# Shared expert's block moved inside the group, in two banks of its own, in a mixture-of-experts layer

## The edit

The shared expert's block is taken out of the list of 16 blocks. Its gate goes to the `in` bank and its up to the `back` bank, it has a third buffer of `th` and of `a` and a fifth one of `h`, and the routed blocks turn through four buffers of `h` where all blocks had three. Its steps stand inside the group: `gu16` after block 9 on TensorE, `th16` in block 10 on ScalarE, `a16` and `b16` at the end of block 10 on VectorE, `d16` in block 12. The routing steps of blocks 10 to 14 are spread anew over blocks 11 to 14, and `wt` stands in block 15.

```diff
-        th = m.sb("d_th", [P, 2, BANK])
-        a = m.sb("d_a", [P, 2, BANK])
+        th = m.sb("d_th", [P, 3, BANK])
+        a = m.sb("d_a", [P, 3, BANK])
-        h = m.sb("d_h", [P, 3, BANK])
+        h = m.sb("d_h", [P, 5, BANK])
...
-        PE = Steps(m.sem("d_pe"), blocks(lambda b: [f"gu{b}"] + ([f"wb{b}"] if b < SH else []) + [f"d{(b - 2) % NB}"]
-                                         + {3: ["back"], 5: ["x"], 6: ["logits"], 16: ["wt"]}.get(b, [])))
-        SC = Steps(m.sem("d_act"), blocks(lambda b: [f"th{b}"] + ([f"wb{b}"] if b < SH else [])
-                                          + {1: ["ev"], 5: ["xin", "x"], 6: ["logits"], 16: ["wt"]}.get(b, [])))
+        PE = Steps(m.sem("d_pe"), blocks(lambda b: [f"gu{b}", f"wb{b}", f"d{(b - 2) % SH}"]
+                                         + {3: ["back"], 5: ["x"], 6: ["logits"], 9: [f"gu{SH}"], 12: [f"d{SH}"],
+                                            15: ["wt"]}.get(b, [])))
+        SC = Steps(m.sem("d_act"), blocks(lambda b: [f"th{b}", f"wb{b}"]
+                                          + {1: ["ev"], 5: ["xin", "x"], 6: ["logits"], 10: [f"th{SH}"],
+                                             15: ["wt"]}.get(b, [])))
-                 9: ["gs", "gt", "eq", "eqtri"], 10: ["beat", "rank", "gm", "masked"], 11: ["go_top8", "top8"],
-                 12: ["go_left", "left", "picked"], 13: ["w", "wsum", "wsum_eps", "wrec", "wts"],
-                 14: ["w1", "rest1", "w2", "rest2", "w3"]}
-        VE = Steps(m.sem("d_dve"), blocks(lambda b: [f"a{b}", f"b{b}"] + ROUTE.get(b, [])))
+                 9: ["gs", "gt", "eq", "eqtri"], 11: ["beat", "rank", "gm", "masked", "go_top8", "top8"],
+                 12: ["go_left", "left", "picked", "w", "wsum"], 13: ["wsum_eps", "wrec", "wts", "w1", "rest1"],
+                 14: ["w2", "rest2", "w3"]}
+        VE = Steps(m.sem("d_dve"), blocks(lambda b: [f"a{b}", f"b{b}"] + ROUTE.get(b, [])
+                                          + ([f"a{SH}", f"b{SH}"] if b == 10 else [])))
...
+        def gate_bank(b):
+            return banks["in"][:, :] if b == SH else banks["g"][:, b % 2, :]
+
+        def up_bank(b):
+            return banks["back"][:, :] if b == SH else banks["u"][:, b % 2, :]
+
+        def h_slot(b):
+            return h[:, 4, :] if b == SH else h[:, b % 4, :]
...
-                pe.wait_ge(VE.sem, VE.at(f"b{b - 2}", it) if b >= 2 else VE.at(f"b{SH - b}", it - 1))
+                if b == SH:
+                    pe.wait_ge(SC.sem, SC.at("logits", it))
+                    pe.wait_ge(VE.sem, VE.at("y", it))
+                else:
+                    pe.wait_ge(VE.sem, VE.at(f"b{b - 2}", it) if b >= 2 else VE.at(f"b{SH - 2 + b}", it - 1))
```

More of the change, by code:

```diff
@@ L1545, in blocks @@
             names = []
-            for b in range(NB):
+            for b in range(SH):
                 names += at(b)
             return names
-        PE = Steps(m.sem("d_pe"), blocks(lambda b: [f"gu{b}"] + ([f"wb{b}"] if b < SH else []) + [f"d{(b - 2) % NB}"]
-                                         + {3: ["back"], 5: ["x"], 6: ["logits"], 16: ["wt"]}.get(b, [])))
-        SC = Steps(m.sem("d_act"), blocks(lambda b: [f"th{b}"] + ([f"wb{b}"] if b < SH else [])
-                                          + {1: ["ev"], 5: ["xin", "x"], 6: ["logits"], 16: ["wt"]}.get(b, [])))
@@ L1554, in __init__, with half @@
-        ROUTE = {0: ["stats"], 1: ["go", "aggr"], 3: ["norm"], 4: ["y"], 7: ["sc", "choice"], 8: ["go_top", "top"],
-                 9: ["gs", "gt", "eq", "eqtri"], 10: ["beat", "rank", "gm", "masked"], 11: ["go_top8", "top8"],
-                 12: ["go_left", "left", "picked"], 13: ["w", "wsum", "wsum_eps", "wrec", "wts"],
-                 14: ["w1", "rest1", "w2", "rest2", "w3"]}
-        VE = Steps(m.sem("d_dve"), blocks(lambda b: [f"a{b}", f"b{b}"] + ROUTE.get(b, [])))
+        def half(b):
+            return 2 if b == SH else b % 2
@@ L1559, in __init__ @@
         PO = Steps(m.sem("d_pool"), ["c0", "c1", "c2", "r1", "r2"] + [f"c{b}" for b in range(3, SH)])
-        LATE = (f"d{NB - 2}", f"d{NB - 1}", "ev", "back", "y")
+        LATE = (f"d{SH - 2}", f"d{SH - 1}", "ev", "back", "y")
         EARLY = ["x", "xin", "logits", "wt", "r1", "r2"] + [n for b in ROUTE for n in ROUTE[b] if n != "y"]
@@ L1582, in gate_up @@
                     pe.wait_ge(SC.sem, SC.at("x", it - 1))
-                pe.wait_ge(VE.sem, VE.at(f"b{b - 2}", it) if b >= 2 else VE.at(f"b{SH - b}", it - 1))
+                if b == SH:
[3 more added lines that the diff above has]
+                    pe.wait_ge(VE.sem, VE.at(f"b{b - 2}", it) if b >= 2 else VE.at(f"b{SH - 2 + b}", it - 1))
                 gate, up = (GATE + b, UP + b) if b < SH else (SHARED, SHARED + 1)
-                pe.matmul(banks["g"][:, b % 2, :], g["wT"][:, gate, :], xT[:, it, :], start=True, stop=True)
-                return pe.matmul(banks["u"][:, b % 2, :], g["wT"][:, up, :], xT[:, it, :], start=True, stop=True)
+                pe.matmul(gate_bank(b), g["wT"][:, gate, :], xT[:, it, :], start=True, stop=True)
+                return pe.matmul(up_bank(b), g["wT"][:, up, :], xT[:, it, :], start=True, stop=True)
             def spread(b):
@@ L1595, in down @@
             def down(b):
-                late = b >= NB - 2
+                late = b in (SH - 2, SH - 1)
                 when = it - 1 if late else it
@@ L1604, in down @@
                 k = DOWN + b if b < SH else SHARED_DOWN
-                return pe.matmul(banks["y"][:, :], g["wT"][:, k, :], h[:, b % 3, :], start=(b == 0),
-                                 stop=(b == SH))
+                return pe.matmul(banks["y"][:, :], g["wT"][:, k, :], h_slot(b), start=(b == 0),
+                                 stop=(b == SH - 1))
             for n in names:
@@ L1650, in on_scalar @@
                     act.wait_ge(PE.sem, PE.at(f"gu{b}", it))
-                    act.wait_ge(VE.sem, VE.at(f"a{b - 2}", it) if b >= 2 else VE.at(f"a{SH - b}", it - 1))
-                    ins = act.activation(th[:, b % 2, :], banks["g"][:, b % 2, :], ACT.Tanh, scale=0.5)
+                    if b == SH:
+                        act.wait_ge(VE.sem, VE.at(f"a{SH}", it - 1))
+                    else:
+                        act.wait_ge(VE.sem, VE.at(f"a{b - 2}", it) if b >= 2 else VE.at(f"a{SH - 2 + b}", it - 1))
+                    ins = act.activation(th[:, half(b), :], gate_bank(b), ACT.Tanh, scale=0.5)
                 elif n[:2] == "wb":
@@ L1671, in on_scalar @@
                 else:
-                    act.wait_ge(PE.sem, PE.at(f"d{SH}", it))
+                    act.wait_ge(PE.sem, PE.at(f"d{SH - 1}", it))
                     act.wait_ge(PE.sem, PE.at("back", it - 1))
@@ L1680, in gate @@
                 dve.wait_ge(SC.sem, SC.at(f"th{b}", it))
-                dve.wait_ge(PO.sem, PO.at(f"c{b - 2}", it) if b >= 2 else PO.at(f"c{SH - 2 + b}", it - 1))
-                return dve.scalar_tensor_tensor(a[:, b % 2, :], th[:, b % 2, :], 1.0, banks["g"][:, b % 2, :],
+                if b < SH:
+                    dve.wait_ge(PO.sem, PO.at(f"c{b - 2}", it) if b >= 2 else PO.at(f"c{SH - 2 + b}", it - 1))
+                return dve.scalar_tensor_tensor(a[:, half(b), :], th[:, half(b), :], 1.0, gate_bank(b),
                                                 ALU.add, ALU.mult)
@@ L1688, in times_up @@
                 if b == SH:
-                    dve.wait_ge(PE.sem, PE.at(f"d{SH - 3}", it))
-                    dst = h[:, b % 3, :]
-                else:
-                    dst = a[:, b % 2, :]
-                return dve.scalar_tensor_tensor(dst, a[:, b % 2, :], 0.5, banks["u"][:, b % 2, :],
+                    dve.wait_ge(PE.sem, PE.at(f"d{SH}", it - 1))
+                    dst = h_slot(b)
+                else:
+                    dst = a[:, half(b), :]
+                return dve.scalar_tensor_tensor(dst, a[:, half(b), :], 0.5, up_bank(b),
                                                 ALU.mult, ALU.mult)
@@ L1827, in on_gpsimd @@
                     pool.wait_ge(SC.sem, SC.at(f"wb{b}", it))
-                    if b < 2:
-                        pool.wait_ge(PE.sem, PE.at(f"d{NB - 2 + b}", it))
-                    else:
-                        pool.wait_ge(PE.sem, PE.at(f"d{b - 3}", it) if b > 2 else PE.at(f"d{SH - 2}", it - 1))
-                    ins = pool.tensor_tensor(h[:, b % 3, :], a[:, b % 2, :], wb[:, b % 2, :], ALU.mult)
+                    if b < 4:
+                        pool.wait_ge(PE.sem, PE.at(f"d{SH - 4 + b}", it if b >= 2 else it - 1))
+                    else:
+                        pool.wait_ge(PE.sem, PE.at(f"d{b - 4}", it))
+                    ins = pool.tensor_tensor(h_slot(b), a[:, b % 2, :], wb[:, b % 2, :], ALU.mult)
                 ins.then_inc(PO.sem, 1)
```

## The computation

```python
topk_idx, topk_w = _gate(x, gate_w, gate_bias)      # sigmoid scores, 2 of 4 groups, top 8, weights
g = einsum('th,eih->eti', x, expert_gate)
u = einsum('th,eih->eti', x, expert_up)
outs = einsum('eti,ehi->eth', silu(g) * u, expert_down)
final = sum over the 8 chosen experts of topk_w * outs
shared = down(silu(x @ shared_gate.T) * (x @ shared_up.T))
x = x + tanh(g_ffn[1]) * (final + shared)            # x on the right is layer-normed inside the layer
```

## The kernel as it stood

| what | value |
|---|---|
| median of the runs | 1646.28 us |
| profiled execution: time, span | 1647.67 us, 1646.1 us |
| last expert layer in the span | about 1227 to 1640 us |
| busy from 1300 to 1600 us (three windows of 100 us): TensorE | 96.96, 96.96, 96.95 us |
| the same, VectorE | 75.30, 74.11, 71.06 us |
| the same, ScalarE | 39.71, 39.24, 40.68 us |
| the same, GpSimd | 41.96, 42.04, 41.93 us |
| granted TensorE clock in these windows | 1.00 |
| one `c` product on GpSimd, mean | 1275 ns |

### One profiled run, no edit

How to read it: one execution, slowest core, us unless ns; L and a number is a source line. 1 busy time by engine, 2 the same in 40 slices (tenths; PEclk the granted TensorE clock), 3 DMA queues, 4 the chain that set the end, 5 groups by cost and what they waited for, 6 DMA issues and landing times. The chain is left out here.

```text
span 1646.1 us, 47952 instructions
## 1 busy us (share of the span) xinstructions
PE 1489.6 (90%) x15296; PEld 1083.0 (66%) x15297; DVE 1203.6 (73%) x2929; ACT 886.5 (54%) x1911; POOL 748.9 (45%) x956
## 2 busy tenths in 40 slices
PE   2999999999999983799579999999959999999997
PEld 1788788778878863799558778777734444444443
DVE  5788888888888873574158888887847668776673
ACT  1676776677676652455336666666524443444432
POOL 4134434433443444122377777777504344344443
PEclk9999999999999987899889999999979999999999
DMA  8600000000000034566300000000000000000000
GB/s 211 186 15 13 18 14 13 16 16 13 13 19 13 13 97 136 148 187 194 97 27 23 22 26 23 22 26 21 13 1 1 7 7 0 6 6 6 6 7 7
DMA packets 83526, 69.36 MB, mean 42 GB/s; under 512 B 17122, under 2 KB 72786, under 8 KB 83346
## 3 DMA queue, kind: packets, MB, share of 16 engines
q1 hardware_dynamic: 65794, 36.54, 8.1%
q0 software_dynamic: 12416, 30.17, 5.9%
q10 hardware_dynamic: 5264, 2.01, 0.4%
HBM read 41.41 MB, written 27.26 MB: 42 GB/s over the span
## 5 line engine op out<-in xcount | busy, mean ns | idle before, releaser
L1832 POOL TENSOR_TENSOR d_h<-d_a,d_wb 128x512 f32<-128x512 f32 x128 | 163.2, 1275 | 259.4 <-DVE d_a L1693 97.3
L1652 ACT ACTIVATE d_th<-d_g_bank 128x512 f32<-128x512 f32 x136 | 81.2, 597 | 235.6 <-PE d_u_bank L1586 228.9
L1682 DVE SCALAR_TENSOR_TENSOR d_a<-d_th,d_g_bank 128x512 f32<-128x512 f32 x136 | 93.2, 685 | 104.3 <-ACT d_th L1652 101.1
L1441 POOL DMA_INDIRECT c_fetched<-expert_outputs,c_out_rows x128 | 139.7, 1091 | 42.5 <-issue 41.5
L456 POOL DMA_INDIRECT expert_tokens<-r_kept,r_rows x128 | 130.9, 1023 | 53.0 <-issue 45.3
L1585 PE MATMUL d_g_bank<-d_xT,wT 128*128 (+1 forms) x272 | 141.5, 602 | 13.9 <-DVE d_h L1693 10.3
L1605 PE MATMUL d_y_bank<-d_h,wT 128*128 128x512 f32 x272 | 139.2, 592 | 0.8 <-PEq L68 0.5
L1586 PE MATMUL d_u_bank<-d_xT,wT 128*128 (+1 forms) x272 | 139.8, 596 | 0.0
L850 POOL TENSOR_TENSOR a_tmp<-a_mv,eps 128x1 f32<-128x1 f32 x32 | 14.5, 453 | 250.1 <-DVE a_mv L827 243.2
L670 PE MATMUL a_ring<-b_values,a_kvT 128*128 128x512 f32 x256 | 127.4, 607 | 0.8 <-PEq L68 0.6
L698 PE MATMUL a_ring<-a_kvT,b_values 128*128 128x256 f32 x512 | 118.4, 385 | 2.0 <-ACTq L68 1.0
(11 more groups left out here) (256 smaller groups left out, 3777.3 us busy)
## 6 DMA issues: line engine op xcount, KB each, us to landing
b_rows<-expert_tokens SPq DMA_DIRECT2D x192, 64.0 KB, 2.0
expert_outputs<-b_y POOLq DMA_DIRECT2D x48, 256.0 KB, 2.9
b_values<-in_L_ffn_values_dram SPq DMA_DIRECT2D x8, 512.0 KB, 5.8
ctx_sb<-in_ctx_dram SPq DMA_DIRECT2D x4, 512.0 KB, 7.8
x_sb<-in_x_dram SPq DMA_DIRECT2D x4, 512.0 KB, 7.8
expert_tokens<-r_kept,r_rows POOLq DMA_INDIRECT x128
c_fetched<-expert_outputs,c_out_rows POOLq DMA_INDIRECT x128, 2.6
out_dram<-x_sb SPq DMA_DIRECT2D x8, 256.0 KB, 2.3
```

What stands on the lines that cost most here:

```text
L1441: pool.indirect_dma_start(fetched[:, j, :], None, g["ys"], bass.IndirectOffsetOnAxis(rows_u[:, j:j + 1], 0), bounds_check=SLOTS0 * P - 1). ...
L1652: ins = act.activation(th[:, b % 2, :], banks["g"][:, b % 2, :], ACT.Tanh, scale=0.5)
L1682: return dve.scalar_tensor_tensor(a[:, b % 2, :], th[:, b % 2, :], 1.0, banks["g"][:, b % 2, :], ALU.add, ALU.mult)
L1832: ins = pool.tensor_tensor(h[:, b % 3, :], a[:, b % 2, :], wb[:, b % 2, :], ALU.mult)
```

## Forecast, written ahead of the run

TensorE was taken to bound the last expert layer; 2 us for seven later group starts and about 1 us at the end gave 1646.3 + 3 = 1649.3 us, between 1641 and 1654 us (faster 0.25, same 0.33, slower 0.42).

## Timing with the edit

The edit cost 0.62% of the run time.

The changed kernel takes 1657.11 us (median of 5 runs, 1654.99 to 1658.55) against 1645.37 us for the kernel before in the same rounds; the ratio, taken over the runs, is 1.0062, 95% interval 1.0048 to 1.0076 (the two medians alone give 1.0071). The profiled execution took 1655.62 us, with a span of 1654.0 us.

What follows compares the result with a forecast made beforehand.

Steps and rivals of the forecast that it cites:

- TensorE bounds the layer: Last expert layer: TensorE is busy 97 of 100 us, so it sets the time; its work stays the same.
- one regular gap of 1.52 us: Before block 0 of a group, waiting for `b16`: seven gaps, 10.6 us in all, and the change takes that wait away.
- The prediction's way to the other side: `w3` ready before TensorE comes to `wt`: seven gaps close, 10.6 us less 1 us at the end, 1636.7 us; faster 0.25.
- `w3` comes later by 1.4 us: On VectorE, `a16` and `b16` stand in front of `w3`, twice 0.69 us, 1.4 us.
- by 1.3 us, in which VectorE idles until block 10: `gu16`, about 1.72 us of TensorE, delays block 10; `a10` moves from 1414.17 to 1415.47, and VectorE idles 1.3 us.
- the new split changes `w3` by tenths only: Routing on VectorE: some tenths allowed for its new split, `w3` ending near 1432.0 instead of 1429.38.
- block 0 starts 0.3 us later: Group start on TensorE: the gate of block 0 starts about 0.3 us after the old 1432.30; 7 x 0.3 = 2 us lost.
- the end takes about 1 us more: Layer end: the last block is now routed, its GpSimd product (1.28 us) before the last down matmul; about 1 us more.

## Looking back

### Why the prediction named the wait and missed the time

What the change did is settled. Before, block 0 of each group of 512 tokens waited 1.52 us on TensorE for the shared expert's last product, since both used the same PSUM banks. The change gives the shared expert's block banks of its own and puts it inside the group. In its place TensorE now waits for `w3`, the last step of the next group's routing on VectorE, before it can turn the routing weights (`wt`) and start the next group, and this wait is longer: 1.90 us. With the routing laid out one block earlier and all else as in the change, the wait is gone and the kernel takes 1636.83 us, 0.9931 of the kernel before. So the loss is the lateness of `w3`: with `w3` in time the same change is worth 10.5 us (1636.83 against 1647.32). On one chip the loss is 9.0 us (1655.02 against 1646.00): 6.0 us stay when the gap is filled with useless matmuls, and 3.0 us go, which are falls of TensorE's clock behind the gap. (In an earlier timing on another chip the kernel with the filled gap was 3.8 us above the kernel before, 1651.10 against 1647.32, so the 6.0 us are uncertain by about 2 us; the rows of the first profile of the changed kernel give 5.6.)

Point by point:

- That TensorE bounds the layer and has one regular gap of 1.52 us, 10.6 us in seven boundaries: right (10.3 us in the profile, as the first gap is 1.14 us). The kernel with the earlier routing has no gap, TensorE is busy 100.00 of 100 us, and a group takes 49.35 instead of 51.08 us. The prediction's way to the other side, `w3` in time, was priced at 9.6 us less than before; that kernel took 10.5 us less.
- That `w3` comes later by 1.4 us, since the shared expert's two products stand in front of it, and by 1.3 us, in which VectorE idles until block 10: right. The products take 0.68 and 0.69 us, and the idle time is 1.26 us.
- That the new split changes `w3` by tenths only, to about 1432.0 on the scale of the old group: too early by 0.4 us. It came at 1432.40. With the old split put back (the routing steps in the blocks in which they stood before) the wait falls from 1.90 to 1.51 us and the kernel takes 1649.46 us, a ratio of 1.0009 with an interval that holds 1. Single rows show part of the reason: three kinds of small steps of this chain on VectorE (a cast, a step with a constant, a step with two inputs in SBUF) stand, when they start beside a GpSimd product, until that product has ended. In the new split the step that makes the weights is held (1.33 us instead of 0.29); in the old one a small step two ahead of it was (0.97 us instead of 0.16). That is 0.2 of the 0.4 us; the rest was not traced to single rows. One of the three casts is held in either split, the second in the old and the last in the new (1.17 us in both), so it makes no difference between the two, but it is on the path: moving one GpSimd product behind the last cast brings that cast back to 0.23 us and the kernel to 1645.93 us.
- That block 0 starts 0.3 us later: this is the term that was mis-sized. It starts 0.82 us later in a group of the loop. Of the difference, 0.27 us is in the end of `wt`, through the later `w3`, and 0.25 us is a gap between `wt` and the gate that the sum did not have. It stands at the five boundaries at which the loop over the groups goes round, in all the kernels in which `wt` waits there; it is absent where the loop is entered or left, and in the kernel in which `wt` does not wait. So it goes with the turn of the loop behind a wait; its cause was not isolated. Over seven boundaries the late starts are 5.0 us, not 2.
- Left out of the sum altogether: TensorE's clock. The prediction took a gap of TensorE to cost its own length. Behind two of seven gaps the granted clock was 0.50, and the next block took 1.7 us longer: 3.4 us. Why these two and not the other four of the same length is open. The gap of 1.52 us before the change had no such fall in the profile, nor had gaps of 1.5 us in the kernel with the old split, so the rows of the old gaps could not show it. At the start of the layer the old profile does show the lower level: the granted clock is 0.50 from 1226 to 1230 us, and the first gate matmul, behind an idle time of 2.92 us, takes 2.05 us instead of 1.12. The Trainium skill, "TensorE: Matmul & The Clock Gate", in its "Part 1: The HAM clock gate", describes a clock of two levels, 2.4 GHz when busy and 1.2 GHz after idling. The trace agrees, with a granted clock of 0.50 and an up matmul of 1.92 us behind the fourth gap, and 1.00 and 1.02 us in the same place one group earlier. That would have been a reason to price a longer gap with more than its length.
- That the end takes about 1 us more: 0.6 us.

The path was right and the sign with it, but the sum of 3 us was about a third of the measured 10 us (1.0062), and the range ended at 1654 us.

The Trainium skill, "SBUF — State Buffer", section "Who interferes with whom", says that VectorE in its two-port modes contends with GpSimd for a shared pair of ports, which the one that issues first holds for its whole instruction while the other blocks, and that a VectorE instruction with two inputs in SBUF contends with a GpSimd instruction that reads SBUF. The rows agree: the cast takes 1.17 us behind the start of a product and 0.23 us without it, and the step with two inputs in SBUF 1.33 against 0.29 us. The rows of the kernel before held this too, so it could have been carried to the new order of steps before the run:

```profile
1427.35 1.35 POOL L1832 TENSOR_TENSOR d_h<-d_a,d_wb 128x512 f32<-128x512 f32 x1 [2.12 <-DVE d_w L1794]
...
1427.61 1.18 DVE L1798 CAST d_w<-d_wrest 128x128 bf16<-128x128 f32 x1
```

### What to carry to other kernels

When a wait is taken away, ask which wait ends next in the same place: here a chain on VectorE ended 1.0 us before TensorE came to ask for it, and the change itself put 2.7 us into that chain. A step that the next stage waits for should not start beside a GpSimd product that it has to sit out; one changed wait on the other side brought 0.9 us a group. And a longer gap on TensorE may cost more than its length, since the clock can fall behind it.

### What the runs showed of the hardware that had not been expected

- Waits of TensorE of 1.88 to 1.90 us before `wt` were followed by a granted clock of 0.50 at two of six boundaries, the same two in two executions of the changed kernel; one fall cost 1.7 us. At one of the two a further 0.25 us of idle time followed, behind 0.42 us of matmuls, at the other none. No fall followed the wait of 1.25 us at the first boundary, gaps of 1.5 us in the profile of the kernel with the old split, or the gap of 1.52 us in the kernel before; with the gap filled none was seen in two executions.
- At the five turns of the loop over the groups, the first matmul of a round started 0.25 to 0.30 us after the last one of the round before had ended, where that one had waited for VectorE; in the kernel with the earlier routing, in which it did not wait, there was no gap.
- The 128x128 cast on VectorE takes 0.23 us alone and up to 1.17 us beside a 128x512 product on GpSimd, and the three-operand step on 128x128 takes 0.29 and 1.33 us. In the same rows the `a` and `b` products, which read one input from PSUM, stay at 0.67 to 0.69 us.
